# A group-norm, 2:4-sparsify and 3x3 convolution kernel: the loop written out, with a new order of the first chunks

## The edit

The loop is gone: every slot is written out. In the beginning, statistics of the first image use bn_stats for four chunks and ScalarE sums for three, closed by one aggregation; weight sums move from GpSimd to VectorE; rows are combined in halves; every engine's order up to slot 2 is written out, and the VectorE statistics of two chunks of the second image are taken by ScalarE. Masks go from one on-chip buffer to the other in four transfers of 32 partitions. In the slots the statistics of the next image end a chunk later: `keep_means` is in slot s = 3, ahead of `sparse`, and there the absolute values and the comparison of the next image's first chunk are both done in the same slot, the comparison after `sparse`.

```diff
-        def slots(eng, slot):
-            def image(i, p):
-                b = 2 * i + p
-                for s in range(CHUNKS):
-                    slot(i, b, p, s, CHUNKS * b + s)
-            with eng.Fori(0, IMAGES // 2 - 1) as i:
-                image(i, 0)
-                image(i, 1)
-            image(IMAGES // 2 - 1, 0)
-            image(IMAGES // 2 - 1, 1)
+        def slots(slot, first=0):
+            for t in range(first, IMAGES * CHUNKS):
+                b, s = divmod(t, CHUNKS)
+                slot(b // 2, b, b % 2, s, t)
...
-            def move_mask(c, following, buf=0):
+            def move_mask(c):
                 sp.wait_ge(mask_done, c + 1)
-                sp.dma_start(mask_out, mask_b[:, :, :].rearrange("p j n -> p (j n)")).then_inc(mask_out_done, 16)
-                if following is not None:
-                    load_block(*following, xb[:, buf, :, :], xb_loaded[buf])
-                sp.wait_ge(mask_out_done, 16 * (c + 1))
-                if isinstance(c, int) and c == 1:
-                    sp.wait_ge(z_done, 1)
-                sp.dma_start(mask_c[:, :].rearrange("p (q n) -> p q n", q=QUARTERS), mask_in).then_inc(mask_moved, 16)
+                for q in range(QUARTERS):
+                    sp.dma_start(mask_c[:, q * QPIX:(q + 1) * QPIX],
+                                 mask_b[GROUPS * q:GROUPS * (q + 1), :, :]).then_inc(mask_moved, 16)
...
-            sp.wait_ge(x_loaded[0][CHUNKS - 3], 16)
+            sp.wait_ge(x_loaded[0][CHUNKS - 2], 16)
             load_block(0, 0, first_blocks[0], xb_loaded[0])
             load_block(0, 1, first_blocks[1], xb_loaded[1])
             load_block(0, 2, first_blocks[2], early_loaded)
-            move_mask(0, (0, 3), 0)
-            sp.wait_ge(mask_moved, 16)
-            move_mask(1, (0, 4), 1)
-            move_mask(2, None)
-            move_mask(3, (0, 5), 0)
             def slot(i, b, p, s, t):
-                if exists(t + 4):
-                    fi, fp, fk = ahead(i, p, s, 6)
-                    move_mask(t + 4, (2 * fi + fp, fk) if exists(t + 6) else None, xb_use(fi, fp, fk)[0])
-            slots(sp, slot)
+                move_mask(t)
+                ahead_by = 3 if t < 2 else 2
+                if t != 2 and exists(t + ahead_by):
+                    fi, fp, fk = ahead(i, p, s, ahead_by)
+                    buf = xb_use(fi, fp, fk)[0]
+                    load_block(2 * fi + fp, fk, xb[:, buf, :, :], xb_loaded[buf])
+            slots(slot)
...
-            split_weights()
-            pool.wait_ge(early_loaded, 64)
-            second_image(0, 1)
-            sum_weights()
-            pool.wait_ge(mask_moved, 16)
-            second_image(2)
-            pool.wait_ge(mask_moved, 32)
-            second_image(3, 4)
-            pool.wait_ge(mask_moved, 48)
-            second_image(5, 6)
+            for k in range(len(SUM_CHUNKS)):
+                nc.gpsimd.memset(first_stats[:, NBN + k, 0:1], float(CPIX)).then_inc(counts_set, 1)
+            pool.wait_ge(w_sparse, 1)
+            G.tensor_scalar(wsp, wsp, w_pow[:, 2:3], WSCALE, ALU.mult, ALU.mult).then_inc(w_scaled, 1)
+            pool.wait_ge(w_scaled, 1)
+            G.tensor_copy(whr, wsp).then_inc(w_high, 1)
+            pool.wait_ge(xb_loaded[1], 64)
+            second_image(0)
+            pool.wait_ge(mask_moved, 64)
+            second_image(1)
+            pool.wait_ge(mask_moved, 128)
+            second_image(2, 3)
+            pool.wait_ge(mask_moved, 192)
+            second_image(4, 5, 6)
...
-            for n, k in enumerate((1, 2, 3, 5)):
+            for n, k in enumerate(SUM_CHUNKS):
                 add_up(0, 0, k, False, 2 * n)
                 add_up(0, 0, k, True, 2 * n + 1)
             absolute(0, 0, 0, 0)
+            absolute(1, 0, 0, 1)
+            act.wait_ge(w_rest, 1)
+            nc.scalar.activation(wlr, wlo32, ACT.Copy).then_inc(w_low, 1)
             square_root(0)
-            absolute(1, 0, 0, 1)
             for n, (bank, srcs, dst, factor) in enumerate(turned):
                 act.wait_ge(w_turned, n + 1)
                 src = w_trans[:, bank, 0:len(srcs) * P].rearrange("p (n o) -> p n o", o=P)
                 nc.scalar.activation(dst, src, ACT.Copy, scale=factor).then_inc(w_kept, 1)
+            def second_sum(k, square):
+                add_up(0, 1, k, square, sums_before(1, k) + int(square))
             absolute(2, 0, 0, 2)
-            for t in range(2):
-                for q in range(QUADS):
-                    seed(t, 0, t, q)
             high(0, 0, 0, 0)
-            add_up(0, 1, 1, False, 8)
-            add_up(0, 1, 1, True, 9)
+            seed(0, 0, 0, 0)
+            seed(0, 0, 0, 1)
+            second_sum(0, False)
+            second_sum(0, True)
+            second_sum(1, False)
+            high(1, 0, 0, 1)
+            keep_m1(0, 0, 0, 0)
+            keep_both(0, 0, 0, 0)
+            second_sum(1, True)
             absolute(3, 0, 0, 3)
-            high(1, 0, 0, 1)
-            for k in (2, 3):
-                add_up(0, 1, k, False, 6 + 2 * k)
-                add_up(0, 1, k, True, 7 + 2 * k)
+            keep_m1(0, 0, 0, 1)
+            seed(1, 0, 1, 0)
+            seed(1, 0, 1, 1)
+            add_bias(0, 0, 0, 0)
+            second_sum(2, False)
+            evacuate_odd(0, 0, 0, 0)
+            keep_both(0, 0, 0, 1)
+            second_sum(2, True)
+            keep_m1(1, 0, 1, 0)
+            add_bias(1, 0, 0, 1)
             high(2, 0, 0, 2)
+            second_sum(3, False)
+            evacuate_odd(0, 0, 0, 1)
+            keep_both(1, 0, 1, 0)
+            seed(2, 0, 2, 0)
             absolute(4, 0, 0, 4)
-            add_bias(0, 0, 0, 0)
-            add_bias(1, 0, 0, 1)
-            act.wait_ge(consts_in, 80)
-            keep_m1(0, 0, 0, 0)
+            keep_m1(1, 0, 1, 1)
+            seed(2, 0, 2, 1)
+            add_bias(2, 0, 0, 2)
+            second_sum(3, True)
+            high(3, 0, 0, 3)
+            keep_both(1, 0, 1, 1)
+            evacuate_odd(1, 0, 1, 0)
+            keep_m1(2, 0, 2, 0)
+            seed(3, 0, 3, 0)
+            second_sum(4, False)
+            absolute(5, 0, 0, 5)
+            evacuate_odd(1, 0, 1, 1)
+            seed(3, 0, 3, 1)
+            add_bias(3, 0, 0, 3)
             def slot(i, b, p, s, t):
-                fi, fp, fk = ahead(i, p, s, 12)
+                fi, fp, fk = ahead(i, p, s, 11)
                 before = sums_before(2 * fi + fp, fk)
                 keep_both(t, p, s, 0)
+                if t == HEAD:
+                    second_sum(4, True)
                 keep_m1(t, p, s, 1)
-                if s == 3 and exists(t + CHUNKS):
+                if t == HEAD:
+                    second_sum(5, False)
+                    high(4, 0, 0, 4)
+                    absolute(6, 0, 0, 6)
+                    second_sum(5, True)
+                if s == 4 and exists(t + CHUNKS):
                     square_root(b + 1)
-                if exists(t + 12):
+                if exists(t + 11):
                     add_up(fi, fp, fk, False, before)
                 evacuate_odd(t, p, s, 0)
                 if exists(t + 2):
                 if exists(t + 1):
                     ni, nq, nk = ahead(i, p, s, 1)
                     keep_m1(t + 1, nq, nk, 0)
+                if s == 3 and exists(t + 4):
+                    absolute(t + 4, *ahead(i, p, s, 4))
                 if exists(t + 3):
                     high(t + 3, *ahead(i, p, s, 3))
-                if exists(t + 5):
+                if s != 2 and exists(t + 5):
                     absolute(t + 5, *ahead(i, p, s, 5))
-                if exists(t + 12):
+                if exists(t + 11):
                     add_up(fi, fp, fk, True, before + 1)
                 evacuate_odd(t, p, s, 1)
                 if exists(t + 2):
                     ni, nq, nk = ahead(i, p, s, 2)
                     seed(t + 2, nq, nk, 1)
-            slots(act, slot)
...
+            slots(slot, HEAD)
...
+            def first_chunk(n):
+                k = BN_CHUNKS[n]
+                dve.wait_ge(x_loaded[0][k], 16)
                 for m in range(BNS):
+                    at = 2 * (BNS * n + m)
                     px = k * CPIX + m * BN
-                    ins = V.bn_stats(out=parts[:, 2 * m:2 * m + 2, :].rearrange("p a b -> p (a b)"),
-                                     in_=xs[:, p, px:px + BN])
-                step(ins)
-                step(V.bn_aggr(out=part_stat[:, 0:2], in_=parts[:, :, :].rearrange("p a b -> p (a b)")))
-                step(V.tensor_tensor(part_stat[:, 2:3], part_stat[:, 0:1], shift[:, 0:1], ALU.add))
-                V.tensor_scalar(sums[:, 0, k:k + 1], part_stat[:, 2:3], float(CPIX), None, ALU.mult).then_inc(parts_done, 1)
-                step(V.scalar_tensor_tensor(out=part_stat[:, 3:4], in0=part_stat[:, 2:3], scalar=part_stat[:, 2:3],
-                                            in1=part_stat[:, 1:2], op0=ALU.mult, op1=ALU.add))
```

(184 more changed lines are left out.)

57 lines of the change are left out of this document (12 added, 45 removed).

## What the kernel has to compute

```python
# x (16, 128, 112, 112) f32, weight (128, 128, 3, 3), bias_p (128,)
def _gn(v, G=32, eps=1e-5):                      # 32 groups of 4 channels
    g = v.reshape(B, G, C // G, H, W)
    m = mean(g, axis=(2, 3, 4)); s = var(g, axis=(2, 3, 4))
    return ((g - m) / sqrt(s + eps)).reshape(v.shape)

def _L0_conv_ref(x, weight, bias_p):
    xs = keep_2_largest_magnitudes_of_4(x, along="channels")
    ws = keep_2_largest_magnitudes_of_4(weight, along="input channels")
    return conv3x3(xs, ws, padding=1) + bias_p

return x + _L0_conv_ref(_gn(x), weight, bias_p)
```

## The kernel as it stood

| what | value |
|---|---|
| time, median of 3 (lowest, highest) | 1942.72 us (1940.36, 1942.91) |
| profiled execution: its own time, its span | 1942.89 us, 1941.3 us |
| busy share PE, DVE, ACT, POOL | 95%, 93%, 72%, 7% |
| mean granted TensorE clock | 0.997 of full speed |
| PE's largest waits: statistics at the start; "issue" | 31.2 us once; 29.3 us in 7 times, the longest 17.9 |
| `absolute` (line 397), mean of one | 1777 ns |
| last step of `threshold` (line 632), mean of one | 2033 ns |
| inject products of one slot in the written-out last pair | 1855.01 and 1863.16 us |
| first convolution product | 72.64 us |

### One profiled run, no edit

The page is one execution under the profiler, slowest core; times in us unless marked ns, Lnnn a source line. Parts: engine busy times, 40 slices in busy tenths (PEclk is TensorE's granted clock), DMA queues, the critical chain, the costliest instruction groups (busy, mean ns, idle before and its releaser), DMA issues.

```text
span 1941.3 us, 28329 instructions
## 1 busy us (share of the span) xinstructions
PE 1846.4 (95%) x9759; PEld 957.8 (49%) x9759; DVE 1799.8 (93%) x1998; ACT 1391.7 (72%) x1684; POOL 136.7 (7%) x247
## 2 busy tenths in 40 slices
PE   0499999999999999999999999999999999999998
PEld 0255554555545555455545555455554555555554
DVE  7999998999999999899999999999999999999982
ACT  4777787777777777777777777777777777775542
POOL 4000000000000000000000000000000000000000
PEclk9999999999999999999999999999999999999999
DMA  8556666566666666666675666656666666665421
GB/s 268 165 162 201 198 198 202 176 204 183 205 187 195 199 197 202 181 199 199 195 204 179 205 201 187 206 172 202 196 199 200 180 206 192 199 180 143 143 77 76
DMA packets 173032, 362.37 MB, mean 187 GB/s; under 512 B 72160, under 2 KB 144096, under 8 KB 172896
## 3 DMA queue, kind: packets, MB, share of 16 engines
q1 hardware_dynamic: 140640, 154.97, 33.3%
q0 software_dynamic: 32256, 205.54, 28.9%
HBM read 232.00 MB, written 128.45 MB: 186 GB/s over the span
## 4 chain that ended last, share of the span: by engine, by line
PE 85%; DVE 5%; ACT 4%; issue 3%; DMA 1%; POOL 1%; SPq 0%; DVEq 0%; ACTq 0%; POOLq 0%
PE banks L808 82%; PE banks L864 2%; ACT x L405 1%; DMA xs<-x 1%; ACT xb L397 1%; ACT junk L460 1%; DVE v L657 1%; DVE v L658 1%; DVE v L659 1%; SPq L271 0%; POOL v L340 0%; DVE first_part L535 0%; DVE m L664 0%; DVE v L656 0%; DVE parts L551 0%
## 5 line engine op out<-in xcount | busy, mean ns | idle before, releaser
L808 PE MATMUL banks<-x,w_hi 128*128 128x444 f16 (+3 forms) x4032 | 834.2, 352 | 0.0
L808 PE MATMUL banks<-v,w_sum 128*128 128x444 f16 (+1 forms) x2688 | 585.5, 354 | 31.3 <-issue 29.3
L808 PEld LDWEIGHTS banks<-x,w_hi 128*128 128x128 f16 x4032 | 395.3, 98 | 367.3 <-issue 2.0
L460 ACT ACTIVATE junk<-xs,shift 128x1792 f16<-128x1792 f32 x214 | 380.7, 1779 | 47.1 <-DVE shift L537 39.9
L808 PEld LDWEIGHTS banks<-v,w_sum 128*128 128x128 f16 x2688 | 263.6, 99 | 276.7 <-issue 36.5
L434 ACT ACTIVATE xs<-banks,w_pow 128x448 f32<-128x448 f32 x224 | 140.1, 625 | 280.5 <-PE banks L864 280.5
L808 PE MATMUL banks<-v,w_hi 128*128 128x444 f16 (+1 forms) x1344 | 329.2, 354 | 0.0
L808 PE MATMUL banks<-v,w_lo 128*128 128x444 f16 (+1 forms) x1344 | 328.8, 354 | 0.0
L647 DVE SCALAR_TENSOR_TENSOR x<-z,params,x 128x1792 f16<-128x1792 f32 x112 | 233.1, 2082 | 31.4 <-ACT x L405 31.3
L414 ACT ACTIVATE m<-banks 128x448 f16<-128x448 f32 x224 | 121.9, 544 | 157.8 <-PE banks L808 157.7
L641 DVE SCALAR_TENSOR_TENSOR z<-xs,params,mask_c 128x1792 f32<-128x1792 f32 x112 | 232.9, 2079 | 0.1
(11 more groups left out here) (85 smaller groups left out, 1249.8 us busy)
## 6 DMA issues: line engine op xcount, KB each, us to landing
xs<-x POOLq DMA_DIRECT2D x112, 896.0 KB, 4.9
out<-xs POOLq DMA_DIRECT2D x112, 896.0 KB, 3.8
xb<-x SPq DMA_DIRECT2D x444, 224.0 KB, 4.4
mask_dram<-mask_b SPq DMA_DIRECT2D x112, 224.0 KB, 2.8
mask_c<-mask_dram SPq DMA_DIRECT2D x112, 224.0 KB, 4.7
xs<-x SPq DMA_DIRECT2D x4, 224.0 KB, 7.7
v<-weight SPq DMA_DIRECT2D x1, 576.0 KB, 3.6
avg_c<-avg_chan SPq DMA_DIRECT2D x1, 64.0 KB, 11.8
```

Source lines behind the costliest of these rows:

```text
L460: nc.scalar.activation(junk[:, :], xs[:, p, pix(k)], ACT.Square if square else ACT.Identity, bias=shift[:, 0:1], scale=1.0, accum_out=sums ...
L808: return nc.tensor.matmul(dst[:, :, u:v], w, src[:, :, u + dx:v + dx], start=start, stop=stop, skip_group_check=True)
```

## A guess before measuring

TensorE was taken as the bound from first cross to last inject, VectorE up to slot 2. Before's 1942.7, less 20 (loop) and 15 (beginning), plus 62 (stalls in s = 3), gave 1970 us, range 1950 to 1984.

## Measured

The edit cost 2.9% of the run time.

The changed kernel takes 1998.32 us (1997.74 to 1998.49, four runs) against 1942.82 us (1940.36 to 1943.99, four runs) for the kernel before: a ratio of 1.0287, with a 95% interval of 1.0269 to 1.0305. It is 55.5 us slower. The profiled execution has a span of 1996.5 us, 55.2 us more than before.

The account below looks back on a forecast made before the run.

Parts of the forecast that it names:

- The wait in the slots: Slot s = 3: the inject waits for VectorE's late second cross, about 4.1 us in each of 15 images, 62 us.
- What the wait does to the clock: Slot s = 3: the sum counted only the stall of about 4.1 us, 62 us over 15 images, with no clock loss.
- The loop: Loop turns: injects 11.8 us apart, 3.7 us over the usual distance; six turns written out give back about 20 us.
- The beginning: Start to chunk 2: first sparse near 41 us, not 51.3; cross of chunk 2 near 110, not 125.4; about 15 us back.
- The next cross comes in time again: After the late second cross in slot s = 3, the following cross is on time; the stall stays about 4.1 us.
- The strongest way to the other side: Slot s = 3: ScalarE or TensorE far enough ahead, comparison ready in time, about 1908 us; chance of faster 0.13.

## Afterwards

### Why the prediction was wrong

The main cause of the measured outcome is the order in slot s = 3. ScalarE takes the absolute values of the next image's first chunk only after it has kept a product of the following chunk, and VectorE compares them in the same slot, ahead of the cross that TensorE's half needs. TensorE waits 4.05 us for that cross in each of 15 images, 61 us in all, and behind each wait its granted clock is 0.50 to 0.66 of full speed over the next 4 us, which costs 31 us more; the new beginning and the missing loop turns give back only some 32 of them. With that one operation of ScalarE moved some 3 us forward the kernel took 1920.43 us (one run) instead of 1998.32; with the old order back from image 1 on it took 1914.32 us.

The direction and the mechanism were forecast; the size was not. The forecast was 1970 us, in a range of 1950 to 1984.

- **The wait in the slots: right.** The step read: from the kept product, absolute, compare with threshold, and cross put the inject 4.1 us late in 15 images, 62 us. The trace has 4.05 us, 61 us in all.
- **What the wait does to the clock: missing, the step that failed.** The sum took a pause of 4.1 us to cost 4.1 us. Behind it the products run slowly, and the next inject comes after 10.0 us in eleven images and 11.3 in four, where 8.3 is the full-speed interval: 11 x 1.7 + 4 x 3.0 = 31 us. With the pause filled by 130 small products the kernel took 1971.97 us (3.5 us of that time are fillers in an image that has no wait). That this is so close to the forecast of 1970 is partly luck: the loop's gain was put 6 us too high, but the beginning's 3 us too low, and the slots around the statistics cost 4.5 us less than before, which the sum left out.

The trace of before had a pause of about the forecast's size. TensorE's timeline at the first two injects of the run, and a window of 4 us (busy us and counts of PE, PEld, DVE, ACT and POOL, then the granted clock, 0.52, and two columns on DMA):

```profile
93.27 0.56 PE L864 MATMUL banks<-m,inject_s 128*128 128x448 f16 x1 [4.89 <-DVE m L664]
...
104.21 0.35 PE L864 MATMUL banks<-m,inject_s 128*128 128x448 f16 x1
...
92.00:96.00 4.00, 2.73 (x8) 1.17 (x9) 3.83 (x10) 2.10 (x3) 0.00 (x0) 0.52 0.00 0
```

Behind 4.89 us of waiting the granted clock was 0.52, and the next inject came after 10.9 us instead of 8.15: 2.8 us on top of the pause. The six loop turns, with pauses of 1.79 to 1.97 us, were a weaker hint: only behind the first, at 317.5 us, did the clock fall (0.60 from 320 to 324 us) and the turn cost 3.8 us; behind the other five it stayed at 1.00. I added the loss of that first turn to the loop's gain, six times, and carried none to the new pause. The Trainium skill's page "TensorE: Matmul & The Clock Gate" says in its Part 1, on the clock gate, that the engine's clock is set by how busy it has been of late and falls to half when idle. The traces here agree for the 4.05 us pause: 0.50 to 0.66 behind it, 1.00 once it was filled.

- **The loop: too large.** The step took the one turn that it had read, 11.8 us between injects, for all six: 3.7 us each, rounded to 20 us in all. The other five are 10.1 us, so that the turns cost 14.1 us. With the loop alone written out the kernel took 1922.13 against 1939.81 us, 17.7 us less, but not all of that lies at the turns: in its trace 2.8 us are at the first chunk and 3.2 us in the slots s = 2. In the changed kernel, whose beginning and slots are its own, 14.1 us count.
- **The beginning: about right.** Forecast: first sparse near 41 us, the first cross of chunk 2 near 110, 15 us won. Measured: 39.56 and 108.03 us. The gain is 18.1 us by the second inject of chunk 2 and not 15. The cross came 2 us earlier than forecast, and the kernel before reached chunk 2 some 3 us later than the 125.4 us that were worked out at full pace (its cross was at 128.57 us), mainly because of the slow 10.9 us interval just shown. The changed beginning gives 2.5 us of that back in the same way: behind 9.2 us of waiting for the cross of chunk 2 the next inject takes 11.1 us, where it took 8.6 before.
- **"The next cross comes in time again": right for the order as changed,** since the interval behind the pause is long by slow products alone and is 8.3 us when they are fast. It doesn't mean that VectorE has time to spare. With the cross put ahead of the comparison TensorE paused 3.26 us a few steps later, for the kept variance, and the kernel took 1978.04 us (one run).

The account of the span: the beginning -18.1, the loop's turns -14.1; for each of 15 images the wait 4.05, slow products 31 / 15 = 2.05, and the intervals with the statistics' products 0.65 us over full pace where before they were 0.95 over it: 5.8 us, 87 in all. Together 54.8 us, against 55.2 measured.

The strongest way to the other side, ScalarE or TensorE being far enough ahead for no wait, did not happen: the chain begins with a product of TensorE's own, so no lead shortens it, and the wait is 4.05 or 4.06 us in all 15 images. That part of the argument holds.

### What to carry to other kernels

Where an engine at 95% waits for one at 93%, moving one step of a third engine behind a product of the first closes a circle that no lead can open: follow the chain from that product back to that engine's next wait, and add up the durations. Then price the pause with what follows it, from a pause of like length that the trace already shows: here 4.05 us cost 6.1 us, and a pause of 4.89 us in the trace of before had cost 2.8 us beyond itself. And when a cost recurs, read more than its first instance: the first loop turn cost 3.8 us, the other five 2.1.

### What the runs showed of the hardware

Whether TensorE's products were slow behind a pause in the slots went with the pause's length, and not sharply:

| pause, us | where | slow behind it | cost beyond the pause, us |
|---|---|---|---|
| 0.88 | absolute values moved forward | 0 of 15 | 0 |
| 1.79 to 1.97 | loop turns of the kernel before | 1 of 6 | 1.7 |
| 2.41 | pause partly filled, 60 small products | 9 of 15 | 1.4 to 1.7 |
| 3.26 | cross ahead of the comparison | 13 of 15 | 1.7 |
| 4.05 | changed kernel | 15 of 15 | 1.7 in eleven, 3.0 in four |

In every slow case the granted clock had a mean of 0.50 to 0.66 over the 4 us from the end of the pause, in every other it stayed at 1.00. Small products, 60 columns wide and about 30 ns each, kept the clock up when they filled all but 0.5 us of the pause (15 of 15). Why two pauses of the same length differ stays open here.

At the start of a run the recorded clock can't be relied on: in the trace of before, behind 17.9 us of idle time, six products took 2.40 us (from 72.64 us), as long as six at the lower clock elsewhere, while the record gives 1.00.

Writing the whole program out, 25,563 profiled instructions in the changed kernel, brought no gaps of its own that the traces show: with the loop alone written out TensorE's "issue" waits fell from seven to one.
